# The router's exponentials on GpSimd as powers of e, in four pieces

### Which function is being tuned?

```python
x = layernorm(x + attn(x, qkv_w, qkv_b, proj_w, proj_b))
x = layernorm(x + xattn(x, ctx, ctx, ctx))      # gelu(x ctx^T) * (x ctx^T), times ctx
# experts
scores = softmax(x @ gate_w.T, axis=-1)          # 8 experts per token
topk_ids, topk_w = grouped_topk(scores)          # best 2 of 4 groups, then best 2 experts
combine = zeros((T, 8)).at[arange(T)[:, None], topk_ids].add(topk_w)
gu = einsum('th,eih->tei', x, w13)
act = silu(gate) * up * combine[:, :, None]
out = einsum('tei,ehi->th', act, w2)
x = layernorm(x + out)
```

### What does the change do?

The exponential of the shifted logits, one ScalarE instruction over 128x32 for each half, becomes four GpSimd instructions over 128x8, each raising a constant tile of e to the shifted logits. For the first half they stand in GpSimd's list at blocks 71, 73, 75 and 77, each behind the low part of that block; for the second half they stand together behind the last block and the fourth root of the norms. VectorE's softmax waits for all four, and its seven pieces of the first half's router move from blocks 72 to 83 to blocks 78 to 89.

```diff
+ROUTER_EXP = (ACC + 16, ACC + 18, ACC + 20, ACC + 22)
...
+        euler = sb("euler", [P, NE], f32)
...
+            link(nc.gpsimd.memset(euler[:, :], 2.718281828459045))
...
+            def router_exp(th, b):
+
+                pool.wait_ge(shifted, th + 1)
+                nc.gpsimd.tensor_tensor(router[:, 1, b, :], euler[:, :], router[:, 0, b, :], ALU.pow).then_inc(exp_ready, 1)
...
                 if k == ACC + 5:
                     root(2)
-            for n in range(3, 6):
+                if k in ROUTER_EXP:
+                    router_exp(0, ROUTER_EXP.index(k))
+            root(3)
+            for b in range(HB):
+                router_exp(1, b)
+            for n in range(4, 6):
                 root(n)
...
-            def router_exp(th):
-                sc.wait_ge(shifted, th + 1)
-                nc.scalar.activation(router[:, 1, :, :], router[:, 0, :, :], ACT.Exp).then_inc(exp_ready, 1)
...
-                if k == ACC + 14:
-                    router_exp(0)
...
-                if u == 11:
-                    router_exp(1)
...
             def route_softmax(th):
-                ve.wait_ge(exp_ready, th + 1)
+                ve.wait_ge(exp_ready, HB * (th + 1))
...
-                if k == ACC + 17:
+                if k == ACC + 23:
                     route_softmax(0)
-                if k == ACC + 19:
+                if k == ACC + 25:
                     route_groups()
-                if k == ACC + 21:
+                if k == ACC + 27:
                     mask_groups()
-                if k == ACC + 23:
+                if k == ACC + 29:
                     beats(masked, NE)
-                if k == ACC + 25:
+                if k == ACC + 31:
                     ties(lt8[:, :, :], NE)
-                if k == ACC + 27:
+                if k == ACC + 33:
                     rank(rank8, NE)
-                if k == ACC + 28:
+                if k == ACC + 34:
                     route_experts(0)
```

### What does the profiler show before the change?

The page is one execution under the profiler, slowest core; times in us unless marked ns, Lnnn a source line. Parts: engine busy times, 40 slices in busy tenths (PEclk is TensorE's granted clock), DMA queues, the critical chain, the costliest instruction groups (busy, mean ns, idle before and its releaser), DMA issues.

```text
span 445.4 us, 7763 instructions
## 1 busy us (share of the span) xinstructions
PE 426.7 (96%) x2915; PEld 278.0 (62%) x2915; DVE 342.8 (77%) x559; ACT 312.2 (70%) x555; POOL 162.8 (37%) x181
## 2 busy tenths in 40 slices
PE   8889999999999999999999999999999999999993
PEld 6453444444344343445878887778767868988883
DVE  4998888888999999345798777679798747678655
ACT  2647888889889898999678878868777752332230
POOL 5747026711782737012444444353344421000001
PEclk9999999999999999999999999999999999999998
DMA  8300000000000000003300200000000000000000
GB/s 270 107 1 0 3 2 1 1 0 2 1 1 1 1 1 2 0 1 96 96 1 0 96 0 3 0 1 1 0 1 1 0 1 0 2 1 1 24 1 24
DMA packets 6862, 8.37 MB, mean 19 GB/s; under 512 B 1572, under 2 KB 5160, under 8 KB 6824
## 3 DMA queue, kind: packets, MB, share of 16 engines
q1 hardware_dynamic: 6264, 7.61, 5.3%
q10 hardware_dynamic: 560, 0.26, 0.2%
HBM read 7.35 MB, written 0.52 MB: 18 GB/s over the span
## 4 chain that ended last, share of the span: by engine, by line
PE 78%; DVE 11%; ACT 5%; issue 4%; POOL 1%; POOLq 0%; DVEq 0%; ACTq 0%
PE psum L909 15%; PE psum L883 12%; PE psum L1101 6%; PE psum L999 4%; PE psum L1000 4%; PE psum L1001 4%; PE psum L1012 4%; PE psum L1013 4%; PE psum L1014 4%; PE psum L1086 3%; PE psum L1088 3%; PE psum L1087 3%; DVE neg_max L1180 3%; DVE hid L1362 2%; PE psum L798 2%
## 5 line engine op out<-in xcount | busy, mean ns | idle before, releaser
L1180 DVE TENSOR_REDUCE neg_max<-psum 128x2 f32<-128x1024 f32 x128 | 149.2, 1220 | 16.4 <-PE psum L852 15.5
L672 ACT ACTIVATE probs<-psum 128x512 f32<-128x512 f32 x224 | 118.4, 597 | 15.4 <-PE psum L883 13.4
L567 POOL TENSOR_TENSOR hid_lo<-hid,hid_hi 128x512 fp32r<-128x512 f32 (+1 forms) x51 | 66.3, 1300 | 96.4 <-ACT hid_hi L686 96.4
L1362 DVE TENSOR_TENSOR hid<-gelu,psum 128x512 f32<-128x512 f32 (+1 forms) x102 | 69.6, 684 | 32.0 <-ACT gelu L702 27.2
L909 PE MATMUL psum<-probs,v_strip 128*32 128x256 f32 x1024 | 79.9, 390 | 2.2 <-ACT o_T L658 1.7
L702 ACT ACTIVATE gelu<-psum 128x512 f32<-128x512 f32 (+1 forms) x102 | 61.2, 600 | 21.6 <-PE psum L1001 21.4
L686 ACT CAST hid_hi<-hid 128x512 fp32r<-128x512 f32 (+1 forms) x102 | 62.8, 616 | 12.0 <-DVE hid L1362 11.3
L883 PE MATMUL psum<-q_st,k_st 32*128 32x512 f32 x224 | 64.9, 495 | 0.4 <-ACT full L611 0.4
L883 PEld LDWEIGHTS psum<-q_st,k_st 32*128 32x128 f32 x224 | 29.3, 181 | 46.1 <-ACT probs L672 22.6
L852 PE MATMUL psum<-k_st,q_st 32*128 32x512 f32 x232 | 57.3, 494 | 0.7 <-DVE q_st L1170 0.5
L723 ACT ACTIVATE silu<-psum 128x512 f32<-128x512 f32 x32 | 19.0, 598 | 48.0 <-PE psum L1088 48.0
(11 more groups left out here) (164 smaller groups left out, 693.8 us busy)
## 6 DMA issues: line engine op xcount, KB each, us to landing
ctx_rows<-in_ctx SPq DMA_DIRECT2D x5, 640.0 KB, 8.7
w_rows<-in_L_ffn_w_weight SPq DMA_DIRECT2D x1, 1024.0 KB, 5.9
x_rows<-in_x SPq DMA_DIRECT2D x2, 256.0 KB, 4.1
out<-x_rows SPq DMA_DIRECT2D x2, 256.0 KB, 2.3
wqkv<-in_L_attn_qkv_w ACTq DMA_DIRECT2D x1, 192.0 KB, 3.5
bias_v<-in_L_attn_qkv_b ACTq DMA_DIRECT2D x1, 64.0 KB, 6.9
wproj<-in_L_attn_proj_w SPq DMA_DIRECT2D x1, 64.0 KB, 9.8
bias_p<-in_L_attn_proj_b SPq DMA_DIRECT2D x1, 64.0 KB, 9.8
```

The lines of the kernel that those rows point to most:

```text
L567: nc.gpsimd.tensor_tensor(hid_lo[0:rows, k % 4, :], hid[0:rows, k % 3, :], hid_hi[0:rows, k % 4, :].bitcast(f32), ALU.subtract).then_inc(x ...
L672: nc.scalar.activation(probs[:, n % 2, hh, :], bank, ACT.Exp, scale=SCALE).then_inc(score_done, 1)
L1180: V.tensor_reduce(neg_max[:, u, kh, b, 2 * p:2 * (p + 1)], slot.rearrange("p (h k) -> p h k", h=2), axis=AX.X, op=ALU.max, negate=True).th ...
L1362: V.tensor_tensor(hid[0:rows, k % 3, :], gelu[0:rows, k % 2, :], cross_bank(k)[0:rows, :], ALU.mult).then_inc(xa_hid, 1)
```

### How long did it take before?

| | |
|---|---|
| time, median of 3 | 445.81 us (445.54 to 446.62) |
| the profiled execution's own time | 447.16 us |
| its span | 445.4 us |
| PE busy | 426.7 us (96%) |
| DVE busy | 342.8 us (77%) |
| ACT busy | 312.2 us (70%) |
| POOL busy | 162.8 us (37%) |

### What happened to the run time?

The kernel needs nearly the same time, 0.22% more.

The changed kernel takes 447.15 us (median of 11 runs, 446.78 to 448.02) against 446.33 us before (11 runs, 445.52 to 446.92). The ratio is 1.0022, with a 95% interval of 1.0013 to 1.0031: about 1 us slower, clear of noise, and smaller than the 0.3% that divides "same" from "slower" in the prediction.

What follows compares the result with a forecast made beforehand. VectorE was taken to bound the kernel around the first router, TensorE the undisturbed blocks. Some 5 us lost around the router instead of 3.3 us led to 447.6 us, 8 times in 10 within 444.9 to 449.0 us.

Steps and rivals of the forecast that it cites:

- What bounds the stretch: Around the first router VectorE bounds the block stage; undisturbed, TensorE does at 1.4 us a block.
- The new wait: Ahead of the first router's softmax, VectorE waits some 4.6 us for GpSimd's last power, in place of 2.70 us.
- TensorE's lead: At the first router, TensorE's lead absorbs about 1.7 us of VectorE's wait; the router's pieces then lose as much as before.
- What the kernel before loses there: Around the first router, 14 blocks take 22.9 us where 19.6 us would do: 3.3 us lost.
- What the removed table loads are worth: First half's exponential: removed loads give about 1.5 us if VectorE's wait is short and covered by TensorE's lead.
- The strongest way to a faster kernel: First router: power stays near 1.1 us, GpSimd keeps up, removed loads give about 1.5 us, 444.3 us; chance of faster 0.14.
- The second half: The second half's exponential changes nothing: TensorE is full there and the four powers are done before they are read.

### Why was the prediction nearly right?

The changed kernel is 0.8 to 1.0 us slower, and the main cause is that VectorE waits 3.04 us for the fourth power of e on GpSimd, directly ahead of the router's pieces, which already give VectorE more work than fits beside the blocks. With the powers two blocks earlier in GpSimd's list and nothing else changed, the kernel took 445.56 us instead of 447.15 us; with the pieces on VectorE two blocks later as well, so that no wait was left, it took 444.99 us. The change exchanged one hold-up ahead of that stretch for a longer one: from block 70 to block 96 the table loads cost 1.4 us and the wait costs 2.5 us, each against a kernel without either.

- **What bounds the stretch: right.** The prediction said that around the first router VectorE sets the pace and TensorE waits. In the profile after, TensorE waits 3.2 us there, five times, always for VectorE's product.

- **The new wait: right in kind, too long.** It was forecast at 4.6 us, as the low part of block 77 (1.3 us), a power of 1.85 us and a backlog of 1.4 us on GpSimd. It was 3.04 us: the power took 1.64 us, not 1.85, and there was hardly a backlog. The estimate nearly doubled the 128x4 power of 1.01 us; the eight columns cost 1.6 times as much as four. And it took a low part and a power together as 3.3 us (its own two durations add up to 3.2 us), so that GpSimd would fall behind in every two blocks, where GpSimd starts the next instruction before the last has ended by the profile. The starts in GpSimd's timeline after give 2.85 us for a low part and a power, against 2.8 us for two blocks:

```profile
316.95 1.30 POOL L575 TENSOR_TENSOR hid_lo<-hid,hid_hi 128x512 fp32r<-128x512 f32 x1
318.21 1.64 POOL L482 TENSOR_TENSOR router<-euler,router 128x8 f32<-128x8 f32 x1
319.81 1.30 POOL L575 TENSOR_TENSOR hid_lo<-hid,hid_hi 128x512 fp32r<-128x512 f32 x1
321.06 1.64 POOL L482 TENSOR_TENSOR router<-euler,router 128x8 f32<-128x8 f32 x1
```

  The Trainium skill, page "Perfetto Trace Analysis", section "GPSIMD Engine Instruction", says that GpSimd's spans in a profile should be read from the spacing of the starts and not from the durations; the trace agrees, with 2.85 us by spacing against 2.94 us by the two durations.

- **TensorE's lead: the step that failed most.** TensorE's lead is the time by which a product of VectorE can come late before TensorE is held. The prediction took 1.7 us off the wait for this lead, so that 2.9 us of the wait were left, and then let the router's pieces lose "as much as before". It gives no number for that; to reach its 5 us it must have been some 2.1 us. The lead is there only once, and the pieces use it up themselves when nothing stands before them: without table loads and without waits they still lose 2.4 us over 26 blocks (38.5 us against 36.1 us). So a wait straight ahead of them costs nearly all of its length. Measured against the 38.5 us, the 3.04 us wait cost 2.5 us, and the 0.75 us that were left of it with the powers two blocks earlier cost 0.8 us: the lead saved some 0.5 us, not 1.7 us. The error on the lead and the error on the wait went against each other, so that the loss of about 5 us that was forecast for the stretch was met by 4.9 us; that is luck.

- **What the kernel before loses there: a little too small.** It was taken as 3.3 us, over 14 blocks; over the whole stretch it is 3.8 us. That is most of why the forecast difference was 1.8 us and the one in the traces 1.1 us, and why more than 0.3% was held likeliest where 0.22% was measured. The forecast time, 447.6 us, came closer to the measured 447.15 us than this difference, again by luck: it was added to 445.81 us, the median of three runs, where the median of eleven is 446.33 us. On that base the same sum gives 448.1 us.

- **What the removed table loads are worth: right in size, for the other side.** The strongest way to a faster kernel was put at a gain of about 1.5 us if the wait vanished. With the first half's exponential replaced by a copy on ScalarE, and so without its two loads, the kernel took 444.72 us, 1.5 us under the 446.18 us before. With the powers on GpSimd and no wait left it took 444.99 us against 446.43 us, 1.4 us less. So the price of the loads is neither their own 2 x 1.28 us nor the 2.70 us that VectorE idles behind them. About half of it, 0.7 us, TensorE loses at once: in the kernel before, two blocks behind the loads take 3.47 us instead of 2.77 us. The prediction took this hold as 0.39 us of a weight load, with the matmuls hardly touched.

```profile
313.12 0.40 PE L999 MATMUL psum<-x1b_T_hi,ctx_T_hi 128*128 128x512 f32 x1
314.63 0.50 PE L999 MATMUL psum<-x1b_T_hi,ctx_T_hi 128*128 128x512 f32 x1
316.59 0.39 PE L999 MATMUL psum<-x1b_T_hi,ctx_T_hi 128*128 128x512 f32 x1
```

  The rest is the delay that is not caught up before the router's pieces begin. With the pieces six blocks later and the loads in place, one trace shows the 0.7 us still lost at once and this rest gone; the time, 445.91 us against 446.18 us, is too close to confirm that.

- **The second half: right.** It was said to change nothing. With the powers in the second half alone the kernel took 446.06 us against 446.18 us. The four powers end at 392.85 us and are read at 395.77 us, and TensorE waits for nothing that the profile shows from 385 to 420 us, with or without the loads.

Not settled is how the remaining 2.4 us of the pieces divide; no run took them apart.

### What carries over to other kernels?

When work moves to an idle engine, look at where its result is ready and where the reader stands in its own list: an in-order engine that reaches the read 3 us early loses those 3 us, however idle the other engine is. A wait directly ahead of an overfull stretch costs nearly its length; with some blocks of slack between, part of it is caught up, though what the bounding engine lost at once stays lost. So move the producer earlier or the reader later until the gap is closed; two blocks each here turned 1 us lost into 1.4 us gained. The lead of the bounding engine can be subtracted once, not from every hold-up in a row.

### What did the runs show of the hardware that was not expected?

**A small VectorE instruction that takes 0.94 us beside GpSimd and 0.17 us without it.** The same router instructions, in the first half (GpSimd makes low parts) and in the second (GpSimd is idle), in the timeline after:

```profile
327.66 1.29 POOL L575 TENSOR_TENSOR hid_lo<-hid,hid_hi 128x512 fp32r<-128x512 f32 x1 [2.11 <-ACT hid_hi L699]
328.05 0.94 DVE L1329 TENSOR_TENSOR router<-router 128x16 f32<-128x16 f32 x1
...
331.61 1.30 POOL L575 TENSOR_TENSOR hid_lo<-hid,hid_hi 128x512 fp32r<-128x512 f32 x1 [2.65 <-ACT hid_hi L699]
331.99 0.94 DVE L1337 TENSOR_SCALAR router<-router 128x16 f32<-128x16 f32 x1
...
396.43 0.17 DVE L1329 TENSOR_TENSOR router<-router 128x16 f32<-128x16 f32 x1
...
397.80 0.17 DVE L1337 TENSOR_SCALAR router<-router 128x16 f32<-128x16 f32 x1
```

Both slow ones end within 0.04 us of the end of GpSimd's low part (328.95 and 332.91 us), as if they waited for it; the products, which read one operand from PSUM, keep their 0.69 us. Five router instructions of the first half are stretched so in this trace: these two, two of 128x256 (1.20 us each, against 0.41 and 0.42 us in the second half) and the last (0.73 against 0.19 us). Together that is some 3.6 us which the overfull VectorE lacks. The kernel before has the same five, each within 0.01 us of these, and a sixth (0.58 against 0.19 us), so they don't make the changed kernel slower. The Trainium skill, page "SBUF — State Buffer", section "Who interferes with whom", says that a VectorE instruction with two SBUF inputs, or in a two-port performance mode, and a GpSimd instruction that reads SBUF exclude each other; the durations agree, 0.94 us against 0.17 us. No run took GpSimd's low parts away, so the share of the 2.4 us that this makes is not measured.

**A power does not hold VectorE off like that.** VectorE's low part beside a power took 0.68 us (at 318.31 us, the power from 318.21 to 319.85 us), as in undisturbed places (0.69 us). It has two SBUF inputs too, and the power reads SBUF, so here the measurement differs from the rule of the Trainium skill just given, and the measurement decides. The other way round, in two runs, both with the powers two blocks earlier, the fourth power started 0.05 to 0.06 us behind a VectorE low part and took 2.12 us instead of 1.64 us; a delay at its start is only the likely reading.

**Table loads without more than their own time.** In the kernel before, a load, the exponential and the load back to the gelu reached from 310.42 to 313.26 us, 2.84 us in all. The Trainium skill, page "ScalarE: Activation LUTs", section "What ACT_TABLE_LOAD costs", puts a switch of tables at a load of 1.28 us and a drain of 1.38 us more; the 1.28 us agree, the drain doesn't show in these rows.
